# Attention stage: turned sums copied by DVE, two maxima ahead of the negated shift

### What does this kernel compute?

```python
attn = jnp.einsum('bhtd,bhsd->bhts', q, k) * hs ** (-0.5)
causal_mask = jnp.arange(T)[None, :] <= rows
full_attn = padded_causal.at[:, :, rows, cols_f].set(future_attention)
sm = jax.nn.softmax(full_attn, axis=-1)
sm_causal = jnp.where(causal_mask, sm[..., :T], 0.0)
causal_x = jnp.einsum('bhts,bhsd->bhtd', sm_causal, v)
new_x = (causal_x + future_x)
```

### Which lines change?

`sums_kept` moves from ACT to DVE and becomes one copy of 4 x 4 x 9 numbers. In each group DVE copies half 1 of the sums of the group whose scores are done (g - 2) after its first 14 maxima, and half 0 of the next (g - 1) after 24 more. The maxima 48 and 49 are reduced ahead of the negated shift, not behind it. Since the first groups have no sums to copy, batch 0 is written out, the loop covers batches 1 and 2, and three copies stand behind the last group.

```diff
@@ vector
-            credit(dve, [top_done, shift_done, neg_done])
+            credit(dve, [top_done, shift_done, neg_done, nd_out])
+            def sums_kept(b, g, half):
+                if g < 0:
+                    b, g = b - 1, g + NG
+                dve.wait_ge(of_t, b * (2 * NG) + (2 * g + half + 2))
+                nd = c.ND[:, bass.ds(b * NC + HB * half, HB), GH * g:GH * g + GH, :]
+                src = c.PS[:, bank_of["sums", half], :].rearrange("p (n h r) -> p n h r", n=HB, h=GH)
+                nc.vector.tensor_copy(nd, src[:, :, :, 0:HS + 1]).then_inc(nd_out, 1)
-            def group(b, g, last_one):
-                reduce(b, g, range(2, NM))
+            def group(b, g, last_one, first_batch):
+                reduce(b, g, range(2, LEAD))
+                if g >= 2 or not first_batch:
+                    sums_kept(b, g - 2, 1)
+                reduce(b, g, range(LEAD, LEAD + 24))
+                if g >= 1 or not first_batch:
+                    sums_kept(b, g - 1, 0)
+                reduce(b, g, range(LEAD + 24, NM))
...
+                if not last_one:
+                    reduce(b, g + 1, range(2))
                 dve.wait_ge(shift_t, done(b, NG, g))
                 dve.wait_ge(r2, before(b, NG, g))
                 nc.vector.tensor_scalar(c.SH[:, 0, :], ..., -1.0, None, ALU.mult).then_inc(neg_done, 1)
-                if not last_one:
-                    reduce(b, g + 1, range(2))
...
-            with dve.Fori(0, B - 1) as b:
+            for g in range(NG):
+                group(0, g, False, True)
+            with dve.Fori(0, B - 2) as k:
                 for g in range(NG):
-                    group(b, g, False)
+                    group(k + 1, g, False, False)
             for g in range(NG):
-                group(B - 1, g, g == NG - 1)
+                group(B - 1, g, g == NG - 1, False)
+            sums_kept(B - 1, NG - 2, 1)
+            sums_kept(B - 1, NG - 1, 0)
+            sums_kept(B - 1, NG - 1, 1)
@@ scalar
-            credit(act, [exp_done, exp_done, of_out, nd_out])
+            credit(act, [exp_done, exp_done, of_out])
-            def sums_kept(b, g, half):
-                act.wait_ge(of_t, (b * NG + g) * 2 + half + 2)
...
-                for h in range(GH):
-                    last = nc.scalar.copy(nd[:, :, h, :], src[:, :, h, 0:HS + 1])
-                last.then_inc(nd_out, 1)
...
                         if u == 4:
                             sums_out(b, g, 0)
-                        if u == 6:
-                            sums_kept(b, g, 0)
                     sums_out(b, g, 1)
-                    sums_kept(b, g, 1)
```

More of the change, by code:

```diff
@@ L1143, in sums_out @@
                 nc.scalar.copy(c.OF[:, :], c.PS[:, 6, :]).then_inc(of_out, 1)
-            def sums_kept(b, g, half):
-                act.wait_ge(of_t, (b * NG + g) * 2 + half + 2)
-                nd = c.ND[:, bass.ds(b * NC + HB * half, HB), GH * g:GH * g + GH, :]
-                src = c.PS[:, bank_of["sums", half], :].rearrange("p (n h r) -> p n h r", n=HB, h=GH)
-                for h in range(GH):
-                    last = nc.scalar.copy(nd[:, :, h, :], src[:, :, h, 0:HS + 1])
-                last.then_inc(nd_out, 1)
             with act.Fori(0, B) as b:
```

### What does the profiler show before the change?

How to read it: one execution, slowest core, us unless ns; L and a number is a source line. 1 busy time by engine, 2 the same in 40 slices (tenths; PEclk the granted TensorE clock), 3 DMA queues, 4 the chain that set the end, 5 groups by cost and what they waited for, 6 DMA issues and landing times. The chain is left out here.

```text
span 1889.4 us, 36851 instructions
## 1 busy us (share of the span) xinstructions
PE 1490.5 (79%) x12856; PEld 886.1 (47%) x12856; DVE 1204.2 (64%) x2774; ACT 721.2 (38%) x1064; POOL 467.2 (25%) x749
## 2 busy tenths in 40 slices
PE   4666569999999957748998998998984666399697
PEld 3333336666656633322333333343333554199497
DVE  3776645555555458858776776776745896456367
ACT  2111112222222214354655655665673332414314
POOL 1554420000000013342232231221222333234501
PEclk8777779999999978886998998999997787599899
DMA  4000000000000003343011121120002212612203
GB/s 130 15 0 0 0 0 1 0 0 0 0 0 0 1 25 122 105 124 55 19 34 22 19 36 19 19 36 19 2 2 91 78 67 82 151 42 55 46 3 48
DMA packets 91951, 69.24 MB, mean 37 GB/s; under 512 B 50080, under 2 KB 72480, under 8 KB 91552
## 3 DMA queue, kind: packets, MB, share of 16 engines
q1 hardware_dynamic: 90992, 66.75, 14.4%
q10 hardware_dynamic: 816, 0.59, 0.1%
HBM read 43.79 MB, written 23.13 MB: 35 GB/s over the span
## 5 line engine op out<-in xcount | busy, mean ns | idle before, releaser
L1044 DVE TENSOR_REDUCE MP<-PS 128x1 f32<-128x512 f32 (+3 forms) x768 | 383.8, 552 | 145.6 <-PE PS L1188 91.3
L1161 ACT ACTIVATE PT<-PS 128x1024 f32<-128x1024 f32 (+3 forms) x384 | 291.8, 812 | 164.2 <-PE PS L1234 163.4
L1184 PE MATMUL PS<-KS,QS 96*128 96x512 bf16 (+3 forms) x768 | 241.8, 349 | 45.2 <-DMA KS<-qk_parts 21.4
L1234 PE MATMUL PS<-QS,KS 99*128 99x512 bf16 (+3 forms) x768 | 190.0, 331 | 21.1 <-ACT PT L1161 14.0
L1117 POOL TENSOR_SCALAR_AFFINE_SELECT PT<-PT 128x256 f32<-128x256 f32 x256 | 102.3, 407 | 399.8 <-ACT PT L1161 398.1
L582 DVE TENSOR_TENSOR HH<-PS,SG 128x1024 f32<-128x1024 f32 x72 | 88.2, 1225 | 145.4 <-PE PS L676 134.5
L1184 PEld LDWEIGHTS PS<-KS,QS 96*128 96x128 bf16 x768 | 72.0, 99 | 225.4 <-DVE MP L1044 121.5
L1211 PE MATMUL PS<-PT,VG 128*32 128x512 f32 (+3 forms) x1536 | 166.0, 504 | 6.4 <-POOL PT L1117 5.6
L630 ACT ACTIVATE SG<-PS 128x1024 f32<-128x1024 f32 x72 | 72.9, 1023 | 253.7 <-PE PS L670 253.7
L659 PEld LDWEIGHTS PS<-WD,HH 128*128 128x128 f32 x1152 | 138.7, 192 | 30.6 <-issue 30.6
L676 PE MATMUL PS<-HT,WU 128*128 128x512 f32 x288 | 136.5, 596 | 11.0 <-DVE HH L582 11.0
(11 more groups left out here) (273 smaller groups left out, 2615.1 us busy)
## 6 DMA issues: line engine op xcount, KB each, us to landing
future_v<-VF SPq DMA_DIRECT2D x8, 1024.0 KB, 4.2
VF<-future_v SPq DMA_DIRECT2D x8, 1024.0 KB
qk_parts<-PARTS SPq DMA_DIRECT2D x24, 256.0 KB, 2.6
QS<-qk_parts SPq DMA_DIRECT2D x96, 64.0 KB
KS<-qk_parts SPq DMA_DIRECT2D x96, 64.0 KB
XR<-ht_mid SPq DMA_DIRECT2D x8, 512.0 KB, 18.8
h<-H SPq DMA_DIRECT2D x8, 256.0 KB, 2.4
H<-h SPq DMA_DIRECT2D x8, 256.0 KB
```

Source lines behind the costliest of these rows:

```text
L1044: nc.vector.reduce_max(c.MP[:, t, half, h:h + 1], c.PS[:, max_bank(u), 0:w], X_AXIS).then_inc(max_taken, 1)
L1161: nc.scalar.activation(c.PT[:, u % 2, p, :, 0:w], c.PS[:, 2 * p:2 * p + 2, 0:w], ACT.Exp).then_inc(exp_done, 1)
L1184: last = nc.tensor.matmul(c.PS[:, bank, 0:w], c.QS[0:KM, slot, h, t * P:(t + 1) * P], c.KS[0:KM, slot, h, 512 * half:512 * half + w], star ...
L1234: mm = nc.tensor.matmul(c.PS[:, h, 0:w], c.KS[0:KA, g, h, s * P:(s + 1) * P], c.QS[0:KA, g, h, first:first + w], start=True, stop=True)
```

### What were the times without the change?

| | |
|---|---|
| median of 3 runs | 1892.92 us (1886.78 to 1895.11) |
| profiled execution: its time | 1891.08 us |
| profiled execution: its span | 1889.4 us, so 1.68 us lie around it |
| attention stage | about 854 to 1426 us of the span |
| busy, share of the span | PE 79%, DVE 64%, ACT 38%, POOL 25% |
| granted TensorE clock, mean | 0.891 of full speed |

### What was expected?

PE was taken to set the pace, standing for ACT's copies, DVE's reductions and loop returns. Terms of 10.0 + 7.4 + 2.6 + 4.4 = 24.4 us off the profiled 1891.1 gave 1866.7 us, range 1859 to 1879.

### Faster or slower?

Run time went down by 1.5%.

The changed kernel takes 1864.1 us (median of 5 runs, 1861.6 to 1866.1) against 1892.9 before, a ratio of 0.985 with a 95% interval of 0.9838 to 0.9863: 1.5% faster. The prediction was 1866.7 us with a range of 1859 to 1879. The profiled execution took 1861.87 us (span 1860.2), 29.2 under the profiled execution of before. The sum said 24.4, so 4.8 us more came out than were counted; most of this text is about where they come from.

A forecast was written before the change was run, and what follows sets the result against it.

The forecast's parts named there:

- Term 1: Half 0 of the sums, read earlier: PE's next maximum no longer waits for ACT's copies, 15 x 0.67 = 10.0 us off.
- Term 2: DVE's copies of the sums: about 0.3 us each, fitting into DVE's waiting time, so their price is 0.
- Term 3: Maxima 48 and 49 ahead of the negation: PE starts maximum 50 earlier, 12 x 0.62 = 7.4 us off in plain groups.
- Term 4: DVE's loop, batch 0 written out: one return less gains 2.35 us, the remaining one 0.3; 2.6 us off.
- Term 5: ACT's three loop returns: branch 1.75 us earlier without the copies, partly lost to PE's lower clock; 4.4 us off.
- Rival C: ACT's loop return becomes free as its shorter code may be at hand: 5 us more, near 1862 us; chance 0.04.

The follow-up runs named there:

- e4: Kernel before with ACT's four copies of half 0 placed after the exponential of unit 5 instead of unit 6: 1884.3 us, ratio 0.996.
- e12: Kernel before with SyncE's load of the queries and keys of a batch's last group issued one group later: 1886.1 us, ratio 0.996.
- e10: Changed kernel with SyncE's load of the queries and keys of a batch's last group issued one group later: 1862.8 us, ratio 0.985.
- e7: Changed kernel with 72 idle instructions put into ACT's loop, so its code is as long as before: 1865.1 us, ratio 0.986.
- e8: Changed kernel with the batch loops of DVE, ACT and PE all written out: 1850.2 us, ratio 0.979.
- e9: Changed kernel with ACT's batch loop alone written out, PE and DVE keeping theirs: 1860.1 us, ratio 0.983.
- e2: Kernel before with only the pair of maxima moved ahead of the negated shift, ACT keeping its copies: 1884.5 us, ratio 0.996.
- e3: Kernel before with only DVE's first batch written out ahead of its loop: 1888.5 us, ratio 0.998.
- e6: Changed kernel with ACT waiting at each batch's end for the turn of half 1's sums, so it branches later: 1869.7 us, ratio 0.988.

### Why the prediction came out as it did

- **Term 1 (half 0, 10.0 us): right.** e4 gives 10.1 with ACT itself copying earlier, and the wait for ND is gone.
- **Term 2 (price 0): right.** 0.30 us a copy as estimated, 0.27 of the 0.45 us idle time left, and a doubled copy leaves plain groups at 31.0. The Trainium skill (VectorE: DVE Perf Modes, Specifications) says that ScalarE sits closer to PSUM. Here DVE's one copy of 144 numbers took 0.30 us and ACT's four of 36 took 0.48 together; copies of one shape on both engines were not tried, so no run here shows what the placement is worth.
- **Term 3 (pair, 0.62 us a group): right to a tenth.** 0.68 with and without the copies. The group's forecast of 31.1 us met 31.0.
- **Term 4 (one return less, 2.6 us): right in sum, not in its parts.** The group at the removed return went from 34.08 to 30.69. Of these 3.39 us, 0.67 are term 1, and of the 2.72 left some 0.36 come with the written-out batch (30.69 against 31.02 to 31.11 for plain groups), which leaves 2.36 for the 2.35 forecast. At the return that stays, 33.86 became 33.17, which is term 1's 0.67 and no more: the 0.3 us forecast there did not come, and DVE's idle time grew to 3.21 us.
- **Term 5 (ACT's return, 4.4 us): mis-sized, 10.6 measured.** The step read right is the branch: from 1.17 us behind the transposes to 0.56 ahead of them, 1.73 us earlier for the 1.75 taken. Two steps behind it missed. First, the time from the branch to the table load was held fixed at what the earlier trace rows show; it fell at the third return from 5.55 to 3.66 us, as the branch now comes ahead of the load that the code had stood behind, and at the first two, where PE's own return ends last, from 5.84 to 4.99 and from 5.88 to 5.70. With that load out of the way in both kernels, e12 and e10, the whole change is worth 114.1 - 107.8 = 6.3 us at batch ends, 2.2 after the plain groups' 4.1; the other 8.4 hang on the load, by one profile of each kernel. Second, I let the lower clock last as long as before ("if it came back to full clock no sooner"); it came back sooner, after some 3.4 us of it instead of 10 at the first end. In PE's time the 10.6 us are some 7.2 of shorter stands, where the term had 5.25, and some 3.3 given back by the clock, where it had 0.9 taken away. That the shorter stand is what brought the clock back sooner follows from their order alone; no run changes the one without the other.
- **The rest.** By these traces terms 1 to 4 were forecast at 20.0 us, and 30.6 - 10.6 = 20.0 came, over 15 groups. Outside them 1.4 us were lost; the time behind the attention differs by up to 5 us among the 14 profiles, so I give it no cause. That the median came within 2.6 us of the forecast is in part luck: term 5 was 6.2 us too small, these 1.4 went the other way, and the sum set out from an execution 1.8 us under its kernel's median.
- **Rival C had its time nearly right, 1862 us, for the wrong reason.** The return is not free, and e7 shows that fewer instructions have no part in it. The rule that it named (the Trainium skill, Runtime: NRT & Kernel Launch, Instruction fetch mechanics: a taken branch out of the window has to fetch its page by DMA before it goes on) agrees with the packet on q14 behind each return of ACT, and with e8, where no branch goes back and no such stop is left. I had used the rule to ask whether the code is there, and not what else stands on its way.

### What carries over to other kernels?

Here a loop that went back paid for code that came by DMA: look in the trace for what else the DMA engines carry between the branch and the first instruction behind it, and move either the branch or the load. When a wait is taken away, price also what the engine behind it will no longer lose: here a shorter stand of PE came with a shorter stretch at the lower clock, while removing or shortening one of two returns (e9, e10) left the other to set the time. And before work is moved to another engine, try it earlier on its own: by its trace e4 had a third of the whole gain (10.1 of 30.6 us) with one digit changed.

### What did the runs show that I had not expected?

- The code behind ACT's branch started mostly 2.8 to 3.3 us after it, twice 1.3 and 2.2, while some 0.75 MB of a load were under way, and 0.9 to 1.2 us without the load (e12); the table load followed the last such packet by 2.1 to 2.4 us at the third returns of before, after, e2, e3, e4 and e6, early or late.
- With DVE's code written out a group of 32 us ran 0.3 us faster than with the same code in a loop (e3), with no branch inside the group, but not where ACT's loop was written out too (30.83 us in e9, 30.87 in e8).
- PE's own return took 3.3 to 3.9 us, with the load and without.
- The last group took 25.6 or 26.9 to 28.6 us, with the granted clock at 1.00 throughout or at 0.50 for a stretch, in kernels of every kind; so single profiles differ by up to 3 us at a place that the edits do not touch.
